# The second graph layer: left weights applied to the summed edge tiles, and the gathered products added by PE

## What was changed

The mean of each edge tile is turned, split and multiplied with the left weights in a new edge stage, so that the table `sum` holds products. Its work beside the tiles (the later weights) is cut into pieces, one after each tile, all on VectorE. The new linear stage `sage_stage` turns, splits and multiplies only `x` (4 chunks), and adds the gathered products into the same accumulation by float32 products with an identity. The left weights are loaded and split in the first stage. `kn.weights` and the gathers are as before.

```diff
-def split_product(pe, out, stationary, moving, chunks, before=None):
+def split_product(pe, out, stationary, moving, chunks, before=None, ends=True):
...
-        last = k == chunks - 1
+        last = ends and k == chunks - 1
         pe.matmul(out, s_lo, m_hi, start=(k == 0), stop=False)
         pe.matmul(out, s_hi, m_lo, start=False, stop=False)
         mm = pe.matmul(out, s_hi, m_hi, start=False, stop=last)
...
+class LaterWeights:
...
+    ATTENTION = list(range(W_GAT1, W_FC))
+    PLAIN = [W_SAGE_R, W_FC, W_FC + 1, W_GCN]
+    PIECES = 5
...
+        self.first = [n * self.PIECES for n in range(6)] + [31, 33, 35, 37]
...
+    def load(self, sp, n):
+        if n >= 2:
+            sp.wait_ge(self.lo_done.sem, self.lo_done.at(n - 1))
+            sp.wait_ge(self.wa_read.sem, self.wa_read.at(4 * min(n - 1, len(self.ATTENTION))))
+        sp.dma_start(self.stage_w[n % 2][:], self.kn.dram["weights"][self.units[n]]).then_inc(self.w_in[n % 2].sem, 16)
...
+        for n in range(2, len(self.units)):
+            before = self.first[n - 2] + (self.PIECES - 1 if n - 2 < len(self.ATTENTION) else 0)
+            if tile == before:
+                if self.units[n - 1] == W_GAT2:
+                    self.attention_row(sp, 1)
+                self.load(sp, n)
...
+    def halves(self, dve, n):
...
+        v.tensor_scalar(hi, rows, W_SCALE, None, ALU.mult).then_inc(self.hi_done.sem, 1)
+        dve.wait_ge(self.hi_done.sem, self.hi_done.at(n + 1))
+        v.scalar_tensor_tensor(out=lo, in0=rows, scalar=W_SCALE, in1=hi, op0=ALU.mult, op1=ALU.subtract)\
+            .then_inc(self.lo_done.sem, 1)
...
+    def logits(self, dve, n, part):
...
+        v.tensor_tensor(self.prod[:], self.stage_w[n % 2][:, half * HC:(half + 1) * HC], self.a_rows[:, side, :], ALU.mult)\
+            .then_inc(self.wa_read.sem, 1)
+        dve.wait_ge(self.wa_read.sem, self.wa_read.at(done + 1))
+        v.tensor_reduce(self.wa[:, 2 * n + half, side * HEADS:(side + 1) * HEADS],
+                        self.prod[:].rearrange("p (h c) -> p h c", h=HEADS), AX.X, ALU.add).then_inc(self.wa_done.sem, 1)
+    def piece(self, dve, tile):
+        for n, first in enumerate(self.first):
+            if tile == first:
+                self.halves(dve, n)
+            elif n < len(self.ATTENTION) and first < tile < first + self.PIECES:
+                self.logits(dve, n, tile - first - 1)
...
+def edge_product_stage(kn, mem):
...
+    T = d.tiles
+    W, O, L = 6, 3, 3
...
+    total = kn.bank[0:2]
+    tp = kn.bank[2:4]
+    mm = kn.bank[4:6]
+    rim = kn.bank[6][0:T, :]
...
+    def sync(sp):
+        for t in range(T):
+            o = t % O
+            weights.loads(sp, t)
+            sp.wait_ge(out_ready.sem, out_ready.at(t + 1))
+            sp.dma_start(dram["sum"][t * P:(t + 1) * P, :], out[o][:]).then_inc(kept[o].sem, 16)
+            sp.dma_start(first[t:t + 1, :], out[o][0:1, :]).then_inc(kept[o].sem, 16)
+            sp.dma_start(last[t:t + 1, :], out[o][P - 1:P, :]).then_inc(kept[o].sem, 16)
...
+    def vector(dve):
+        v = nc.vector
+        for t in range(T):
+            u = t % 2
+            dve.wait_ge(hi_done.sem, hi_done.at(t + 1))
+            if t >= 2:
+                dve.wait_ge(prod.sem, prod.at(t - 1))
+            v.scalar_tensor_tensor(out=z_lo[u][:].rearrange("p k n -> p (k n)"), in0=tp[u][:], scalar=A_SCALE,
+                                   in1=z_hi[u][:].rearrange("p k n -> p (k n)"),
+                                   op0=ALU.mult, op1=ALU.subtract).then_inc(lo_done.sem, 1)
+            weights.piece(dve, t)
+        weights.finish(dve)
...
+    def scalar(act):
+        def matrix(t):
+            if t >= L:
+                act.wait_ge(summed.sem, summed.at(t - L + 1))
+            act.activation(lhs[t % L][:], kn.apart[:, t, :], ACT.Identity, scale=-1.0, bias=kn.ones[:, 0:1])\
+               .then_inc(lhs_ready.sem, 1)
+        def take_mean(t):
+            act.wait_ge(summed.sem, summed.at(t + 1))
+            if t >= 2:
+                act.wait_ge(turned.sem, turned.at(t - 1))
+            act.activation(mean[t % 2][:], total[t % 2][:], ACT.Copy, scale=kn.mean_scale[:, t:t + 1])\
+               .then_inc(evacuated.sem, 1)
+        def high_part(t):
+            u = t % 2
+            act.wait_ge(turned.sem, turned.at(t + 1))
+            if t >= 2:
+                act.wait_ge(prod.sem, prod.at(t - 1))
+            act.activation(z_hi[u][:].rearrange("p k n -> p (k n)"), tp[u][:], ACT.Copy, scale=A_SCALE)\
+               .then_inc(hi_done.sem, 1)
+        def take_product(t):
+            o = t % O
+            act.wait_ge(prod.sem, prod.at(t + 1))
+            if t >= O:
+                act.wait_ge(kept[o].sem, kept[o].at(t // O * 48))
+            act.copy(out[o][:], mm[t % 2][:]).then_inc(out_ready.sem, 1)
+        for t in range(L - 1):
+            matrix(t)
+        for t in range(T + 2):
+            if t + L - 1 < T:
+                matrix(t + L - 1)
+            if t < T:
+                take_mean(t)
+            if 1 <= t <= T:
+                high_part(t - 1)
+            if t >= 2:
+                take_product(t - 2)
+    def tensor(pe):
+        def sum_rows(t):
+            pe.wait_ge(lhs_ready.sem, lhs_ready.at(t + 1))
+            pe.wait_ge(gathered[t % W].sem, gathered[t % W].at(16 * (t // W + 1)))
+            if t >= 2:
+                pe.wait_ge(evacuated.sem, evacuated.at(t - 1))
+            pe.matmul(total[t % 2][:], lhs[t % L][:], rows[t % W][:], start=True, stop=True).then_inc(summed.sem, 1)
+        def turn(t):
+            u = t % 2
+            pe.wait_ge(evacuated.sem, evacuated.at(t + 1))
+            if t >= 2:
+                pe.wait_ge(lo_done.sem, lo_done.at(t - 1))
+            for k in range(4):
+                ins = pe.transpose(tp[u][:, k * P:(k + 1) * P], mean[u][:, k * P:(k + 1) * P], kn.ident[:])
+            ins.then_inc(turned.sem, 1)
+        def multiply(t):
+            u = t % 2
+            pe.wait_ge(lo_done.sem, lo_done.at(t + 1))
+            if t >= 2:
+                pe.wait_ge(out_ready.sem, out_ready.at(t - 1))
+            split_product(pe, mm[u][:], lambda k: (z_hi[u][:, k, :], z_lo[u][:, k, :]),
+                          lambda k: (kn.weights(False, W_SAGE_L, k), kn.weights(True, W_SAGE_L, k)), 4)\
+                .then_inc(prod.sem, 1)
+        for t in range(T + 2):
+            if t < T:
+                sum_rows(t)
+            if 1 <= t <= T:
+                turn(t - 1)
+            if t >= 2:
+                multiply(t - 2)
+        for o in range(O):
+            pe.wait_ge(kept[o].sem, kept[o].at(48 * len(range(o, T, O))))
...
-def linear_stage(kn, layer):
+def sage_stage(kn):
...
-    chunks = 8 if sage else 4
-    unit = W_SAGE_L if sage else W_GCN
-    bias = V_SAGE_B if sage else V_GCN_B
...
+    a = two("l_a", [P, S, D], F32)
+    z_hi = two("l_z_hi", [P, 4, D], F16)
+    z_lo = two("l_z_lo", [P, 4, D], F16)
...
+    tp = kn.bank[0:4]
+    mm = kn.bank[4:8]
...
-                pool.wait_ge(turned[u].sem, turned[u].at(i * chunks))
+                pool.wait_ge(mid.sem, mid.at((g - 1) * 4))
             for s in range(S):
-                gather_sums(kn, pool, z[u][:, s, :], dram["sum"], g, s, sum_in[u])
+                gather_sums(kn, pool, a[u][:, s, :], dram["sum"], g, s, sum_in[u])
...
     def tensor(pe):
-        def turn(i, u, some=range(chunks)):
-            g = i * 2 + u
-            if sage:
-                pe.wait_ge(x_in[u].sem, x_in[u].at(i * 16 + 16))
-                pe.wait_ge(sum_in[u].sem, sum_in[u].at(16 * S * (i + 1)))
-            else:
-                pe.wait_ge(z_ready[u].sem, z_ready[u].at(i * (2 * S) + 2 * S))
-            for k in some:
-                pe.wait_ge(lo_done.sem, lo_done.at(g * chunks + (k - 1 if k >= 2 else 0)))
-                rows = z[u] if k < 4 else x[u]
-                for s in range(S):
-                    ins = pe.transpose(tp[k % 2][:, s * P:(s + 1) * P], rows[:, s, (k % 4) * P:(k % 4 + 1) * P],
-                                       kn.ident[:])
-                ins.then_inc(turned[u].sem, 1)
-        def group(i, u, last):
-            g = i * 2 + u
-            pe.wait_ge(lo_done.sem, lo_done.at(g * chunks + chunks))
+        def turn(g, k):
+            i, u = divmod(g, 2)
+            pe.wait_ge(x_in[u].sem, x_in[u].at(i * 16 + 16))
+            pe.wait_ge(lo_done.sem, lo_done.at((g - 1) * 4 + k + 1))
+            for s in range(S):
+                ins = pe.transpose(tp[k][:, s * P:(s + 1) * P], x[u][:, s, k * P:(k + 1) * P], kn.ident[:])
+            ins.then_inc(turned.sem, 1)
+        def add_sums(g, m):
+            i, u = divmod(g, 2)
+            pe.wait_ge(sum_in[u].sem, sum_in[u].at(16 * S * (i + 1)))
+            for s in range(S):
+                ins = pe.matmul(mm[m][:, s * P:(s + 1) * P], a[u][:, s, m * P:(m + 1) * P], kn.ident[:],
+                                start=False, stop=(s == S - 1))
+            return ins
+        for k in range(4):
```

(268 more changed lines are left out.)

44 lines of the change are left out of this document (12 added, 32 removed).

## The program it belongs to

```python
def _L1_gnn_ref(x, edge_index, W_l, b_l, W_r, gamma, beta):
    src, dst = (edge_index[0], edge_index[1])
    agg = jax.ops.segment_sum(x[src], dst, num_segments=n)
    cnt = jax.ops.segment_sum(jnp.ones((src.shape[0],), x.dtype), dst, num_segments=n)
    mean_agg = agg / jnp.maximum(cnt, 1.0)[:, None]
    h = mean_agg @ W_l.T + b_l + x @ W_r.T
    mu = jnp.mean(h, axis=0)
    var = jnp.var(h, axis=0)
    h = (h - mu) * jax.lax.rsqrt(var + EPS) * gamma + beta
    return jax.nn.relu(h) + x
```

## Where the time went without the edit

| | |
|---|---|
| median of 3 runs | 4138.68 us (4137.36 to 4145.64) |
| profiled execution | 4137.12 us, span 4135.1 us |
| PE busy | 3554.7 us (86%) |
| DVE busy | 2089.7 us (51%) |
| ACT busy | 1479.1 us (36%) |
| POOL busy | 1476.6 us (36%) |
| second layer's edge stage, from its first weight load to the next stage's first load | 661.26 to 800.98 us |
| second layer's linear stage, to its last store | 800.98 to 1308.3 us |

### Its profile

How to read it: one execution, slowest core, us unless ns; L and a number is a source line. 1 busy time by engine, 2 the same in 40 slices (tenths; PEclk the granted TensorE clock), 3 DMA queues, 4 the chain that set the end, 5 groups by cost and what they waited for, 6 DMA issues and landing times. The chain is left out here.

```text
span 4135.1 us, 57582 instructions
## 1 busy us (share of the span) xinstructions
PE 3554.7 (86%) x20056; PEld 2138.1 (52%) x20056; DVE 2089.7 (51%) x3927; ACT 1479.1 (36%) x2584; POOL 1476.6 (36%) x1231
## 2 busy tenths in 40 slices
PE   4589994499997999988399999999777999948974
PEld 3134441255553777766266666666554555514543
DVE  7167775523332444437644343330566878605668
ACT  1333332322222444435233233332343344343357
POOL 2445543332221222235333333230436666434312
PEclk7789997699998999999699999999998999989985
DMA  1667776633343566549686766763777776466548
GB/s 67 211 181 198 199 183 203 214 127 129 122 131 113 194 220 217 209 168 279 203 229 198 202 201 200 207 176 89 211 216 265 264 265 254 163 216 201 176 162 276
DMA packets 533322, 800.08 MB, mean 193 GB/s; under 512 B 287494, under 2 KB 287494, under 8 KB 531152
## 3 DMA queue, kind: packets, MB, share of 16 engines
q1 hardware_dynamic: 466000, 577.37, 42.7%
q0 software_dynamic: 67200, 221.25, 18.5%
HBM read 470.83 MB, written 263.59 MB: 178 GB/s over the span
## 5 line engine op out<-in xcount | busy, mean ns | idle before, releaser
L325 PE MATMUL bank<-w_lo,t_r_hi 128*128 128x344 f16 (+1 forms) x2560 | 837.3, 327 | 0.0
L326 PE MATMUL bank<-w_hi,t_r_hi 128*128 128x344 f16 (+1 forms) x2560 | 837.1, 327 | 0.0
L324 PE MATMUL bank<-w_hi,w_lo 128*128 128x344 f16 (+1 forms) x1280 | 419.2, 327 | 30.9 <-DMA w_lo<-g_row_lo 30.9
L2250 DVE SCALAR_TENSOR_TENSOR t_z<-w_lo,t_z 128x256 f32<-128x256 f32 x320 | 209.2, 714 | 441.2 <-DMA w_lo<-h 438.5
L2224 POOL TENSOR_TENSOR t_row_lo<-t_r,t_row_hi 128x1024 f16<-128x1024 f32 x80 | 184.6, 2308 | 513.2 <-ACT t_row_hi L2271 513.0
L324 PE MATMUL bank<-l_z_hi,w_lo 128*128 128x512 f16 x960 | 364.4, 380 | 1.4 <-DVE l_z_lo L2633 1.4
L325 PE MATMUL bank<-l_z_lo,w_hi 128*128 128x512 f16 x960 | 364.3, 379 | 0.0
L326 PE MATMUL bank<-l_z_hi,w_hi 128*128 128x512 f16 x960 | 364.1, 379 | 0.0
L1463 POOL DMA_INDIRECT l_z<-sum,slot_i x160 | 165.9, 1037 | 484.1 <-PE bank L1833 284.8
L326 PEld LDWEIGHTS bank<-w_hi,t_r_hi 128*128 128x128 f16 x2560 | 250.9, 98 | 168.6 <-issue 0.8
L324 PE MATMUL bank<-w_hi 128*128 128x344 f16 x960 | 297.5, 310 | 45.8 <-DMA w_hi<-t_row_lo 45.8
(11 more groups left out here) (332 smaller groups left out, 7005.6 us busy)
## 6 DMA issues: line engine op xcount, KB each, us to landing
w_lo<-h SPq DMA_DIRECT2D x160, 512.0 KB
h<-b_wide SPq DMA_DIRECT2D x80, 516.0 KB, 2.9
h<-w_hi SPq DMA_DIRECT2D x80, 516.0 KB, 3.2
sum_gat<-a_out SPq DMA_DIRECT2D x80, 514.0 KB
l_x<-x SPq DMA_DIRECT2D x40, 1024.0 KB
sum<-e_out SPq DMA_DIRECT2D x120, 256.0 KB
g_x<-in_x SPq DMA_DIRECT2D x20, 1024.0 KB
x<-g_y SPq DMA_DIRECT2D x20, 1024.0 KB
```

The lines of the kernel that those rows point to most:

```text
L324: pe.matmul(out, s_lo, m_hi, start=(k == 0), stop=False)
L325: pe.matmul(out, s_hi, m_lo, start=False, stop=False)
L326: mm = pe.matmul(out, s_hi, m_hi, start=False, stop=last)
L2250: ins = v.scalar_tensor_tensor(out=z[u][:, s, cols], in0=hrow[:, s, cols], scalar=z[u][:, s, HC + h:HC + h + 1], in1=z[u][:, s, cols], op0 ...
```

## A guess before measuring

PE was taken to bound the linear stage and to lead the new edge stage. From 4138.7 us, 180 less for the linear stage, 50 more for the edge stage and 2 for the first gave about 4011 us, range 3980 to 4060.

## On the chip

Faster: a run takes 3.3% less time than it did.

The changed kernel takes 4002.81 us (median of four runs, 3999.22 to 4006.65), the kernel before 4138.02 us (median of four): a ratio of 0.9671, 95% interval 0.9653 to 0.9689, 135 us less. The profiled execution took 3999.93 us, its span is 3998.2 us.

What follows compares the result with a forecast made beforehand.

Steps and rivals of the forecast that it cites:

- The linear stage was bound by PE, and shrinks by PE's work: Second layer's linear stage: PE sets its length; rounds of 3.9 us make 312 us instead of 484, 172 us less.
- Their price, twice that of a transpose: Linear stage: each identity product estimated at 0.22 us, four per round 0.87; the range allows 0.35 us each, 42 us more.
- The first product no longer waits for the gathers: Start of the linear stage: the first product needs only x, not the gathers, put at 8 us more gain.
- The transfers have room: Linear stage: DMA share 0.41 before; the same bytes in 15.6 us a group would be about 210 GB/s.
- The edge stage can take the product, since PE idled there: Second layer's edge stage: PE busy 58 of 110 us before; stage grows from 140 to about 190 us, 50 more.
- Filling and draining: Edge stage: time for filling and draining, put at about 25 us beside 160 us for 40 tiles.
- VectorE was put at 3.4 us a tile: Edge stage: 2.4 us for a piece of logit weights and some 0.7 for the low half, so PE should lead.
- The earlier start is worth 18 us: Edge stage: starts some 18 us earlier, since ScalarE no longer splits weights first; PE had waited 35.8 us.
- PE keeps its full clock: Edge stage: PE, at 4.0 us a tile, should lead VectorE and keep its clock, which was 0.70 before.
- The strongest way to slower: Half clock in edge stage, 160 us more, and late gathers in linear stage, 80 us: about 4250 us; slower 0.03.
- Nothing changes behind: Everything behind the second layer's linear stage: forecast difference 0 us.
- The first stage's extra weights: First stage: gains one weight unit, costing 2 us.

## Afterwards

### Why the prediction was right, and which terms were off

The main cause: the second layer's left product now runs over the edge tiles, 40 x 128 = 5120 rows, instead of the gathered sums of all nodes, 20 x 512 = 10240 rows. It left a stage in which PE was busy without a gap, and went into one in which PE stood idle for about half the time. The linear stage fell from 507.3 to 326.2 us, the edge stage grew from 139.7 to 175.8. When the 12 matmuls were put back into each product of the new linear stage, that stage took 533.5 us and the kernel 4207.67. Fewer rows alone do not make the gain: in the whole kernel PE's busy time fell from 3554.7 to 3491.0 us, 64 less, and its idle time by 73, so more than half of the 137 us between the two profiled spans is idle time that was filled or left out.

**The linear stage was bound by PE, and shrinks by PE's work: right.** The forecast was rounds of 3.9 us instead of 6.05. Measured is 3.92, which is 80 x 2.13 = 170 us less, where the forecast had 172. By parts: 80 x 12 matmuls at 0.216 us are 207 us and 80 x 4 transposes at 0.109 are 35 us, taken out; the identity products put 71 us back (80 x 0.89). With them left out the stage took 258.1 us, 68 less. Their price, twice that of a transpose, was an estimate from the two records that the profile counts for a float32 product against one for a transpose, and it held: 0.22 us each, against 0.109. The Trainium skill, FP8 and Floating Point Precision, section TensorE Precision Notes, says that a true float32 product takes four passes. The trace agrees: the float32 sum of 512 columns takes 0.86 us, four times the 0.216 of a float16 matmul of that size.

**The first product no longer waits for the gathers: right, but this was not all of it.** The forecast was 8 us. The first product of the stage started 25.4 us after the first load of `x` before and 13.1 us after it now, 12 us earlier. The gathers account for 6.6 us: PE's first transpose started 12.3 us into the stage, after a wait for the gathers, and starts at 5.7 now, after the load of `x`. The other 5.7 us lie between this transpose and the product, where 20 blocks are turned now instead of 40; the reason given in the forecast, the gathers, does not cover them.

**The transfers have room: right.** The forecast was about 210 GB/s; the new stage moves 205, at a DMA share of 0.62. Without the identity products it moved 255, and PE was still busy for 239.6 of 241 us.

**The edge stage can take the product, since PE idled there: right, but the cost was over-sized, 50 us forecast and 36 measured.** The term that was mis-sized is the length put together for the new stage, about 190 us, where 175.8 were measured. A tile was put at 4.0 us and takes 3.88. The products of the 40 tiles run from 677.5 to 829.8 us, 152 us rather than 160: 5 us from the shorter tile, and 3 us because the first three sums and two sets of transposes lie ahead of them, in the time for filling. Filling and draining took 15.0 and 8.5 us, 23.5 against the 25 forecast; 160 and 25 were then rounded up to 190. VectorE was put at 3.4 us a tile, though the two parts named for it, 2.4 and 0.7, add to 3.1; it was busy for 89 of 110 us, 3.2 us a tile, and PE for all 110, so PE led as forecast.

**The earlier start is worth 18 us: right.** With only the weight loading and splitting changed, and all products left in the linear stage, the edge stage fell by 17.1 us to 122.6. Its first sum started 17.3 us earlier within the stage, and from there to the end the stage took 114 us in both. The whole kernel then took 0.9964 of the time before (0.9952 to 0.9977). Measured against that stage, the left product costs the edge stage 53 us for 121 us of PE work. Of the other 68 us, 47 ran in time in which PE had stood idle (62 us in that stage, 15 in the changed one). The remaining 21 us came back as the sums got shorter, when the granted clock of the stage rose from 0.71 to 0.95. Before, ScalarE waited 55 us for stores of earlier tiles between 690 and 800 us, and PE 42 us for ScalarE. After, no wait for a store is left among the long ones. That the stores set the tile's pace before is read from these waits; it was not tried by itself.

**PE keeps its full clock: right.** The strongest way to slower was half clock in the edge stage and late gathers. The granted clock was 0.70 from 690 to 800 us before, where PE was busy for 58 of 110 us, and 1.00, the upper of its two levels, after, where it was busy for all of it. Late gathers did not occur either: in the linear stage PE waited once for a load of `x`, 8.9 us at the start, and never for the gathers.

**Nothing changes behind: missed, by 7 us.** The span behind the linear stage's last store is 2833.7 us after and 2826.8 before, in stages whose program did not change. It is 2833 to 2834 us in three other kernels too: the changed one without the identity products, the changed one with the 12 matmuls put back, and the one before with only the weight loading changed. The last of these has all products where they were, so the 7 us are no effect of the products. Nor do they sit in one place: from the linear stage's last store to the first store of the next attention sums the changed kernel takes 2.9 us more than before, the one with only the weight loading changed 0.4 us less. Nine runs of the kernel before lie between 4137.28 and 4146.71 us, and its profiled execution, 4137.12, just below them. Whether the 7 us come with the weights' part, which all four kernels have, or are scatter stays open. The first stage's extra weights cost 1.2 us, forecast 2.

That the sum, 4011 us, came within 8.2 us of the measured 4002.81 is in part luck: the terms that were off stand against each other, 14 us too much for the edge stage and 7 us too little behind, and within the linear stage 2 us too much for the rounds and 4 us too little for the earlier first product.

### What to carry to other kernels

Look for a linear product that can be applied ahead of an expansion: here the left weights act on 5120 edge rows instead of 10240 node rows. Price the move stage by stage: PE time taken out of a stage without PE gaps counts in full (170 us by rounds, 181 with the earlier first product), while PE time put into a stage in which PE waits counts only in part: 53 us of 121 here, since 47 fell into idle time and 21 came back from sums that got shorter at the higher granted clock. Work that opens a stage, such as a weight split ahead of the first tile, is worth moving even where the pace is set by something else: it shifted the whole edge stage by 17 us.

### What the runs showed of the hardware

A transpose of a float32 128 x 128 block on PE costs half a float32 identity product of the same size: 0.109 us against 0.22 at the full granted clock, start to start. The durations do not show it: single records are 273 ns for the transpose and 275 ns for the product, as they overlap. The Trainium skill, TensorE: Matmul & The Clock Gate, section Part 4: PE-mode transpose, gives about 275 ns for a bf16 transpose of 128 x 128 in one kernel's context. The float32 records here are as long, 273 ns, but in a row of transposes one is worth 0.109 us, and it is this price by which the rounds of 3.92 us add up.
